# Gathered attention regrouped: paired score products, early division, stationary values

**Trace summary.** One profiled execution on the slowest core, in us unless ns is written; L12 is line 12 of the kernel. 1 busy time (PEld: TensorE's weight loads), 2 busy tenths in 40 slices (PEclk: granted clock), 3 DMA queues, 4 the chain that ended last, 5 costly groups with the idle time before them and its releaser, 6 DMA issues. The chain is left out here.

```text
span 5162.2 us, 77232 instructions
## 1 busy us (share of the span) xinstructions
PE 4411.3 (85%) x27192; PEld 2722.3 (53%) x27192; DVE 3055.0 (59%) x6178; ACT 2560.2 (50%) x5404; POOL 1282.5 (25%) x1361
## 2 busy tenths in 40 slices
PE   3799999898989999999889999999988506999998
PEld 1355555455555555555455555555554305888887
DVE  4665666656665665656665656665563355666666
ACT  0455555555555555555555555555556332444443
POOL 1122222222222222222222222222212102444443
PEclk7899999999999999999999999999999758999998
DMA  3211111111211111211122111112100002222221
GB/s 110 82 60 63 58 58 58 63 64 61 64 59 58 59 59 63 67 58 58 62 67 66 59 63 58 58 59 65 60 26 17 14 0 64 72 72 72 72 72 58
DMA packets 192660, 307.37 MB, mean 60 GB/s; under 512 B 40416, under 2 KB 80288, under 8 KB 192288
## 3 DMA queue, kind: packets, MB, share of 16 engines
q1 hardware_dynamic: 192288, 302.48, 18.2%
HBM read 182.52 MB, written 117.70 MB: 58 GB/s over the span
## 5 line engine op out<-in xcount | busy, mean ns | idle before, releaser
L634 DVE TENSOR_REDUCE nmax<-PS 128x2 f32<-128x1024 f32 x1024 | 1252.9, 1224 | 836.9 <-PE PS L888 829.3
L536 ACT ACTIVATE probs<-PS 128x1024 f32<-128x1024 f32 x1024 | 1050.5, 1026 | 691.7 <-PE PS L875 686.5
L875 PE MATMUL PS<-qs,ks 50*128 50x512 f32 x2048 | 528.2, 512 | 158.4 <-ACT probs L536 157.6
L888 PE MATMUL PS<-ks,qs 48*128 48x512 f32 x2048 | 448.7, 433 | 189.7 <-DVE nmax L634 170.8
L510 POOL TENSOR_TENSOR pl_own<-pl_own,recl 128x768 f32<-128x768 f32 x192 | 281.6, 1467 | 1317.6 <-DVE recl L696 1317.6
L742 PE MATMUL PS<-probs,vx 128*17 128x512 f32 x4096 | 551.5, 611 | 0.0
L875 PEld LDWEIGHTS PS<-qs,ks 50*128 50x128 f32 x2048 | 195.7, 188 | 495.6 <-issue 256.7
L552 ACT ACTIVATE pl_own<-PS,nml 128x256 f32<-128x256 f32 (+1 forms) x768 | 333.6, 446 | 135.0 <-DVE nml L645 69.5
L888 PEld LDWEIGHTS PS<-ks,qs 48*128 48x128 f32 x2048 | 206.7, 198 | 228.9 <-DVE nmax L634 201.6
L839 PE MATMUL PS<-ident,pl_own 128*128 128x128 f32 x1344 | 245.0, 302 | 50.2 <-ACT xn L552 28.9
L1229 ACT ACTIVATE ph<-PS,nmh 128x257 f32<-128x257 f32 x256 | 118.3, 475 | 313.8 <-DVE nmh L1260 313.8
(11 more groups left out here) (231 smaller groups left out, 9029.7 us busy)
## 6 DMA issues: line engine op xcount, KB each, us to landing
parts_d<-parts SPq DMA_DIRECT2D x256, 256.0 KB, 2.0
qs<-parts_d SPq DMA_DIRECT2D x768, 64.0 KB, 2.2
ks<-parts_d SPq DMA_DIRECT2D x768, 64.0 KB, 2.2
xT_s<-in_xT_dram SPq DMA_DIRECT2D x32, 512.0 KB, 3.6
xn<-in_x_dram SPq DMA_DIRECT2D x32, 512.0 KB, 3.6
norm_d<-xn SPq DMA_DIRECT2D x32, 512.0 KB, 2.6
light_d<-x SPq DMA_DIRECT2D x32, 512.0 KB, 2.9
norm<-norm_d SPq DMA_DIRECT2D x32, 512.0 KB, 4.8
```

The source lines that it names most:

```text
L536: nc.scalar.activation(probs[:, 2 * (n % 3):2 * (n % 3) + 2, :], PS[:, 2:4, :], ACT.Exp).then_inc(s_p, 1)
L634: nc.vector.reduce_max(top[:, u // 2 % 4, u % 2, :], PS[:, 0:2, :], AX.X, negate=True).then_inc(s_max, 1)
L875: ins = nc.tensor.matmul(PS[:, 2 + a, :], ks[par][rows, slot, t * P:(t + 1) * P], qs[par][rows, slot, :], start=True, stop=True)
L888: ins = nc.tensor.matmul(PS[:, a, :], qs[1 - par][rows, slot, t * P:(t + 1) * P], ks[1 - par][rows, slot, :], start=True, stop=True)
```

**Starting point.**

| what | value |
|---|---|
| median of three runs | 5180.89 us |
| the profiled execution: time, span | 5163.9 us, 5162.2 us |
| TensorE, VectorE, ScalarE busy in the span | 85%, 59%, 50% |
| one phase of the gathered attention (first score product to the next phase's) | 4809.31 to 4835.27 us |
| VectorE busy from 4600 to 4900 us | 202.65 us |
| exponentials of a head, ScalarE L1229 | 475 ns |
| high part of a key tile, ScalarE L1213; low part, VectorE L1285 | 591 ns; 692 ns |
| one-hot of 128x256 numbers from SBUF, VectorE L1313 | 346 ns |
| one of the four output operations, VectorE L1340 | 497 ns |
| maximum of a head, VectorE L1260 | 418 ns |
| transposed exponentials of a head taken out, ScalarE L1233 | 383 ns |

**Computes.**

```python
k = concatenate([null_k, k], axis=2); v = concatenate([null_v, v * scores], axis=2)
sim = einsum('bhid,bhjd->bhij', q, k) * SCALE      # 128 queries x 257 keys
attn = softmax(sim, axis=-1)
o = einsum('bhij,bhjd->bhid', attn, v)
heavy = o.transpose(0, 2, 1, 3).reshape(b, -1, H * DH) @ Wout.T
out = out.at[br, iq].set(heavy * sq[..., None])    # the other rows: null_q
return out + light
```

**Patch.** The scores of two heads are issued as a pair, their products alternating between the upper and the lower 64 rows. ScalarE's exponential also writes its sum. After the tiles of each odd step VectorE takes the reciprocal of two sums and multiplies the two heads' exponentials by it in place, and writes the null key's share into a small matrix. A tile T holds the four transposes of two heads. A tile O holds two heads, the values stationary and the transposed probabilities moving, so that the output comes out already transposed; its high and low parts are taken from it directly. The null values times the output weights are computed once at the start, and one product with the transposed null shares opens hv. The last T, O and nT of a sequence are done in the next phase. The output's transposes and the division on it are gone, and three pieces of VectorE's work stand one step later.

```diff
 HEAVY_TILES = (
-    ("ga 0 gather", "S 0 heads", "S 1 heads", "skv 0 gather", "ga 1 gather", "T 0 heads", "S 2 heads"),
-    ("T 1 heads", "S 3 heads", "O 0 heads", "oT 0 final"),
-    ("T 2 heads", "S 4 heads", "q 0 gather", "O 1 heads", "hv 0 final"),
-    ("T 3 heads", "S 5 heads", "k 0 gather", "O 2 heads"),
-    ("T 4 heads", "S 6 heads", "sc 0 final", "O 3 heads", "sc 1 final"),
-    ("T 5 heads", "S 7 heads", "k 1 gather", "O 4 heads"),
-    ("T 6 heads", "v 0 gather", "O 5 heads"),
-    ("T 7 heads", "O 6 heads", "v 1 gather", "O 7 heads"),
+    ("S 0 heads", "S 1 heads", "T 3 final", "ga 0 gather"),
+    ("O 3 final", "nT 0 final", "skv 0 gather", "ga 1 gather"),
+    ("S 2 heads", "S 3 heads", "T 0 heads", "q 0 gather"),
+    ("hv 0 final", "O 0 heads", "k 0 gather"),
+    ("S 4 heads", "S 5 heads", "T 1 heads", "sc 0 final"),
+    ("O 1 heads", "sc 1 final", "k 1 gather"),
+    ("S 6 heads", "S 7 heads", "T 2 heads", "v 0 gather"),
+    ("O 2 heads", "v 1 gather"),
 )
 HEAVY_TAKEN_BY = {"S": BY_ACT, "T": BY_ACT, "O": BY_DVE, "ga": BY_DVE, "skv": BY_DVE, "q": BY_DVE, "k": BY_DVE,
-                  "v": BY_ACT, "oT": BY_DVE, "hv": BY_DVE, "sc": BY_DVE}
-HEAVY_SPLIT = ("ga", "q", "k", "oT", "hv")
+                  "v": BY_ACT, "nT": BY_ACT, "hv": BY_DVE, "sc": BY_DVE}
+HEAVY_SPLIT = ("ga", "q", "k", "O", "hv")
...
-            nq_b = sb3("nq_b", [P, E]); nv_b = sb3("nv_b", [P, H2, W2H])
+            nq_b = sb3("nq_b", [P, E]); nv_col = sb3("nv_col", [P, M2]); nv_blk = sb3("nv_blk", [P, M2, P]); nw = sb3("nw", [P, E])
...
-                    dve.wait_ge(h_zero, 1)
+                    nc.vector.memset(nv_blk[:, :, :], 0.0).then_inc(h_zero, 1)
+                    nc.vector.memset(pn[:, :, :], 0.0).then_inc(h_zero, 1)
+                    dve.wait_ge(h_zero, 3)
                     dve.wait_ge(h_w, 16 * 7)
+                    for m in range(M2):
+                        for a in range(2):
+                            nc.vector.tensor_copy(nv_blk[D2 * a:D2 * (a + 1), m, 2 * m + a:2 * m + a + 1],
+                                                  nv_col[D2 * a:D2 * (a + 1), m:m + 1]).then_inc(h_blk, 1)
...
+                    dve.wait_ge(h_nw, 1)
+                    nc.vector.tensor_copy(nw[:, :], PS[:, 2, 0:E])
+
+                @block.tensor
+                def _(pe):
+                    pe.wait_ge(h_w, 16 * 7)
+                    pe.wait_ge(h_blk, H2)
+                    for m in range(M2):
+                        ins = nc.tensor.matmul(PS[:, 2, 0:E], nv_blk[:, m, :], w_in[2][:, m, :], start=m == 0, stop=m == M2 - 1)
+                    ins.then_inc(h_nw, 1)
...
-                                        elif kind == "oT":
-                                            ins = nc.scalar.activation(oaT[:, HI, :, :].rearrange("p m s -> p (m s)"), b, ACT.Copy)
+                                        elif kind == "O":
+                                            ins = nc.scalar.activation(oaT[:, HI, n, :], b[:, 0:NQ], ACT.Copy)
...
                                     if kind == "S":
                                         act.wait_ge(h_max, H2 * before(f, "heads") + n + 1)
                                         if n >= 4:
-                                            act.wait_ge(*taken(f, "O", n - 4))
+                                            act.wait_ge(h_full, full(f, "T", n // 2 - 2))
                                         elif had(f, "heads"):
-                                            act.wait_ge(*taken(f - 1, "O", n + 4))
-                                        ins = nc.scalar.activation(ph[:, n % 4, :], b[:, 0:NKV + 1], ACT.Exp, bias=nmh[:, n:n + 1])
+                                            act.wait_ge(h_full, full(f - 1, "T", 2) if n < 2 else full(f, "T", 3))
+                                        ins = nc.scalar.activation(ph[:, n % 4, :], b[:, 0:NKV + 1], ACT.Exp, bias=nmh[:, n:n + 1],
+                                                                   accum_out=sumh[:, n:n + 1])
                                     else:
                                         act.wait_ge(h_full, full(f, kind, n))
                                     if kind == "T":
-                                        ins = nc.scalar.activation(pTh[:, n % 4, :], b[:, 0:NKV], ACT.Copy)
+                                        ins = nc.scalar.activation(pTh[:, n % 2, :], b, ACT.Copy)
+                                    elif kind == "nT":
+                                        ins = nc.scalar.activation(pnT[:, :], b[:, 0:NQ], ACT.Copy)
                                     elif kind == "v":
                                         act.wait_ge(*taken(f, "skv"))
-                                        ins = nc.scalar.activation(vh[:, 1 - par, n, :, 0:D2], b.rearrange("p (h d) -> p h d", d=D2),
-                                                                   ACT.Copy, scale=skv[:, n:n + 1])
+                                        ins = nc.scalar.activation(vh[:, 1 - par, n, :], b, ACT.Copy, scale=skv[:, n:n + 1])
                                     ins.then_inc(h_act, 1)
...
                                     if kind == "O":
-
-                                        ins = nc.vector.scalar_tensor_tensor(out=ou[:, n, :], in0=nv_b[:, n, :],
-                                                                             scalar=ph[:, n % 4, NKV:NKV + 1], in1=b[:, 0:W2H],
-                                                                             op0=ALU.mult, op1=ALU.add)
+                                        dve.wait_ge(h_hi, high(f, kind, n))
+                                        ins = nc.vector.tensor_tensor(oaT[:, LO, n, :], b[:, 0:NQ], oaT[:, HI, n, :], ALU.subtract)
...
+                                if "heads" in has and m % 2:
+
+                                    j = m // 2
+                                    done, pair = before(f, "heads"), slice(2 * j, 2 * j + 2)
+                                    dve.wait_ge(*taken(f, "S", 2 * j + 1))
+                                    link(nc.vector.reciprocal(rech[:, pair], sumh[:, pair]))
+                                    slots = slice(2 * (j % 2), 2 * (j % 2) + 2)
+                                    for r in range(2):
+                                        nc.vector.tensor_scalar(ph[:, slots.start + r, 0:NKV], ph[:, slots.start + r, 0:NKV],
+                                                                rech[:, 2 * j + r:2 * j + r + 1], None, ALU.mult).then_inc(h_div, 1)
+                                    if done > 1:
+                                        dve.wait_ge(h_full, full(f - 1, "nT", 0))
+                                    nc.vector.tensor_tensor(pn[:, par, pair], ph[:, slots, NKV:NKV + 1].rearrange("p h a -> p (h a)"),
+                                                            rech[:, pair], ALU.mult).then_inc(h_div, 1)
...
-                                if "final" in has and m == 4:
+                                if "final" in has and m == 5:
...
-                                if "heads" in has and m == 5:
+                                if "heads" in has and m == 6:
...
-                                if "final" in has and m == 6:
+                                if "final" in has and m == 7:
...
-                            if "heads" in has:
-                                dve.wait_ge(*taken(f, "O", 7))
-                                link(nc.vector.reciprocal(rech[:, :], ou[:, :, D2]))
-                                nc.vector.tensor_tensor(oa[:, :].rearrange("p (h d) -> p h d", d=D2), ou[:, :, 0:D2],
-                                                        rech[:, :].rearrange("p (h a) -> p h a", a=1).broadcast_to([P, H2, D2]),
-                                                        ALU.mult).then_inc(h_oa, 1)
...
                                     if kind == "S":
+                                        if n % 2:
+                                            continue
+                                        if place >= 7:
+                                            pe.wait_ge(*at_place(place - 7))
                                         if n == 0 and had(f, "gather"):
                                             pe.wait_ge(*taken(f - 1, "q"))
                                             pe.wait_ge(*taken(f - 1, "k", 1))
-                                        r = D2 * (n % 2)
-                                        ins = product(b[:, 0:NKV + 2], lambda part: qh[r:r + D2, par, part, n // 2, :],
-                                                      lambda part: kh[r:r + D2, par, part, n // 2, :], True, True)
+                                        into = (b, bank(f, kind, n + 1))
+                                        for step_, (of_q, of_k) in enumerate(((LO, HI), (HI, LO), (HI, HI))):
+                                            for r in range(2):
+                                                ins = nc.tensor.matmul(into[r][:, 0:NKV + 2], qh[D2 * r:D2 * r + D2, par, of_q, n // 2, :],
```

(51 more changed lines are left out.)

**Outcome.** The kernel now needs 8.7% more time.

The kernel got slower: 5626.83 us (median of 4 runs, 5621.99 to 5638.72) against 5177.94 us before, a ratio of 1.0871 with a 95% interval of 1.0844 to 1.0898. The profiled execution spans 5623.8 us; before 5162.2 us.

What follows compares the result with a forecast made beforehand. TensorE was taken as the limit of the gathered attention, with latency the limit after the change. Saving 4.5 us against 8 - 1.2 us of waits was written as 80 to 160 us over 32 sequences, likeliest +120: 5300 us, range 5120 to 5420.

Steps and rivals of the forecast that it cites:

- 4.5 us saved: Gathered attention, TensorE: the gain taken per sequence, within an estimate of 3.5 to 5 us less work.
- 8 - 1.2 us of waits added: Gathered attention: new TensorE waits taken as 8 us per sequence, less the 1.2 us it already waited.
- TensorE's saving: Gathered attention, per sequence: cheaper paired scores, value products and grouped transposes, less a null product; 3.5 to 5 us.
- the chain from the last tile through low part and division: Transposes wait for VectorE's division after the odd step: about 2.3 us, 0.7 covered, some 1.6 at three of four pairs.
- the value products wait behind exponentials: Gathered attention: ScalarE takes exponentials ahead of the transposes; value products wait about 2 us more, up to three times.
- some will overlap, so I take 8: Gathered attention: waits placed one after another come to about 10 us per sequence, cut to 8 for overlap.
- strongest way to the other side: In-order waits overlap with queued products and come to 3 us only; nearly all TensorE's saving kept, about 5100 us.

**Why the prediction was right in its direction and wrong in its size.**

The prediction was 5300 us in a range of 5120 to 5420. The kernel took 5626.83 us, so the direction was right and the size wrong: 449 us more than before instead of about 120, and outside the range. The largest step that failed is that it kept TensorE's products at the duration they had before; its clock fell, and that cost 7.4 us of a phase.

**Main cause.** The change put the division of a pair's exponentials between scores and transposes, and in an order in which each engine reaches what TensorE needs too late. VectorE divided only after it had taken out the last tile of the odd step; ScalarE took out the transposed probabilities only after two exponentials, whose maxima stood behind VectorE's statistics, one-hots or output. TensorE sat idle 11.0 us of a phase of 40.9, against 1.2 of 25.9 before, and its clock fell from 0.99 of full speed to 0.74. With the division moved to the head of the step the kernel took 5314.94 us; with the transposes ahead of the scores as well 5121.25 us, the same instructions in another order. That is 506 us less, and below the 5177.94 us from before the change.

**The account of one phase**, 15.0 us longer: idle time +9.8 us; TensorE's busy time +5.2 us, which is 2.2 us less work at the full clock (22.5 against 24.7) and 7.4 us more (29.9 against 22.5) because the same work ran in part at the lower clock. The 22.5 us are those of the kernel with division and transposes moved, whose clock is 1.00. The prediction's terms, 4.5 us saved and 8 - 1.2 us of waits added, come to +2.3 us a phase. The other 12.7 us are 7.4 of the clock, 3.0 of waits (11.0 for 8) and 2.3 of the saving (2.2 for 4.5).

**Its sums.** Those +2.3 us a phase make 74 us in 32 sequences, not the 80 to 160, likeliest 120, that it wrote. And its parts of TensorE's saving, scores from 6.7 to 3, values from 4.6 to 2.5, transposes 1, less 0.5 for the null product, come to 6.3 us, not to 3.5 to 5.

**Right: the chain from the last tile through low part and division.** The transposes of a pair wait for its division, and VectorE divides only when the last tile of the step has been taken out. The prediction had a wait of about 1.6 us for this at three of four pairs. Measured were 1.82 and 1.81 us behind the two key tiles and 3.21 us behind the gathered tile, 6.8 us a phase. The first two are the sum that was made; the third is longer because of GpSimd (below).

**Right in place, too large in size: the value products wait behind exponentials.** Forecast were about 2 us up to three times; in one phase 1.97, 0.95 and 0.74 us were measured, 3.9 us on the mean (the 0.95 us ended with VectorE's sums, the other two with ScalarE's copy of the transposed probabilities).

**Too low: "some will overlap, so I take 8".** The waits placed one after another had come to about 10 us, and 11.0 us of idle time were measured. That the 10 came near is in part luck: the transposes waited 6.8 us, not three times 1.6, and the value products 3.9, not about 6. With GpSimd's two long operations made into shorter copies TensorE was idle 9.3 us of a phase of 37.3, still more than 8. The discount had no row behind it. It took 3 us a phase, some 90 us of the kernel, out of the forecast. The prediction's strongest way to the other side, waits of only 3 us and about 5100 us, is what the reordered kernel came close to, with 1.9 us of idle time in 24.4 and 5121.25 us.

**Missing: the clock.** The forecast kept TensorE's products at the duration of the rows before. The granted clock from 4600 to 4900 us was 0.99 before and 0.74 after, and it sat at 0.50 for several microseconds behind most groups of waits, which cost 7.4 us of a phase. When the waits were filled with 42 useless products of the identity, the clock rose to 0.97 and the kernel took 5501.84 us, 125 us less. The trace before has one such place in these 300 us: behind waits of 1.21 and 0.35 us near 4803 the clock was 0.50 from 4805 to 4807 us, value projections started every 0.43 us instead of 0.23, and the phase took 27.8 us instead of 25.9. In the other phases the first of these waits was 0.82 to 0.86 us, and the clock stayed at 1.00. So the rows before had the price of a low stretch, 1.9 us, and that waits came ahead of it, but not how often longer waits would bring it on. The Trainium skill, TensorE: Matmul & The Clock Gate, section "HAM oscillation — how this bites in real kernels", describes a kernel whose bursts each start at the low clock because of the waits between them. The trace agrees in part: the burst behind the wait of 3.21 us began at 0.50, where the clock had stood already ahead of that wait, but behind the wait of 1.97 us TensorE worked at 1.00 for another 2 us before the clock fell.

**Missing: GpSimd beside VectorE.** The two divisions were priced at some 0.35 us each by the one-hot's shape, which is their median (354 ns). But those of the first pair ran beside GpSimd's subtraction of 2.34 us and took 2.48 us together, and the four output operations ran beside its addition of 2.38 us and took 3.7 us instead of 1.74. With both made into copies of 1.04 us the kernel took 5519.82 us, 107 us less, 3.6 us a phase. The Trainium skill, GPSIMD Engine Reference, section "Specifications", says that GpSimd's SBUF interfaces are shared with VectorE and that they contend when VectorE reads two inputs from SBUF or runs in a mode that uses both ports. The trace agrees that they contend, with 2216 ns for one division against a median of 354. A division reads one tile and a column of scalars; in which mode VectorE ran it no run shows.

**Mis-sized: what TensorE saves.** The prediction had 3.5 to 5 us a phase and took 4.5; the reordered kernel shows 2.2 us. The scores were the largest error, the value products the next. The three score groups of 42.0, 30.5 and 30.3 us were added to 6.7 us a phase, but a group's busy time holds time in which instructions of the other groups run too. From TensorE's timeline before:

```profile
4809.31 0.39 PE L196 MATMUL PS<-kh,qh 64*128 64x258 f32 x2
...
4809.87 1.05 PE L1386 MATMUL PS<-scol,oh 128*128 128x2 f32 x8
...
4822.02 0.56 PE L1373 MATMUL PS<-vh,pTh 128*128 128x65 f32 x4
4822.41 0.39 PE L1367 MATMUL PS<-ident,ph 128*128 128x128 f32 x2
4822.73 0.38 PE L196 MATMUL PS<-kh,qh 64*128 64x258 f32 x1
...
4823.28 0.75 PE L1421 MATMUL PS<-hv,ohT 128*128 128x256 f32 x4
```

By the starts, a head's three score products took 0.55 us (4822.73 to 4823.28). But heads 0 and 1, which already stood next to each other in the list before, took 0.56 us together (4809.31 to 4809.87). So the scores cost seven such stretches, 3.9 us a phase. After the change each of the four pairs takes 0.55 us (4805.56 to 4806.11), 2.2 us a phase: the saving is 1.7 us and not 3.7. The value products of a head took about 0.39 us (4822.02 to 4822.41), 3.1 us a phase, and after the change those of a pair take 0.59 us at the full clock, 2.4 us a phase: a saving of 0.7 us and not 2.1.

**What stays open.** The three causes do not add. The low clock follows from the waits, and the blocking lengthens them: moving the division alone gave 312 us, filling the waits 125 and shortening GpSimd's operations 107, and division and transposes moved together 506 us. Both moves also took VectorE's divisions or output operations away from GpSimd's long operations (the longest output operation fell from 2562 to 565 ns with both), so a part of the 506 us is less blocking and not the order by itself; how large a part no run separates.

**What to carry to other kernels.**

Where TensorE is the limit with 1 us of idle time in a phase, a new step between two of its products is priced by its place in each engine's order, not by its duration: here the same instructions took 5626.83 us in one order and 5121.25 us in another. Put what TensorE will wait for ahead of everything on its engine that it does not need, count the waits at full length unless a row shows an overlap, and then price TensorE's work behind them at the lower clock too. Look at what another engine will run beside a moved operation. Take an engine's cost from the starts of its instructions and not from a sum of groups that overlap.

**What the runs showed of the hardware.**

- Filling TensorE's waits with useless products raised its granted clock from 0.74 to 0.97 and shortened the kernel by 125 us.
- A wait of 1.97 us was followed by a granted clock of 0.50, and it fell only about 2 us after the wait, while TensorE was busy again. Before the change, one phase with a first wait of 1.21 us was followed by 0.50, while phases with 0.82 to 0.86 us kept 1.00.
- A float32 TENSOR_SCALAR of VectorE on SBUF is held while some operations of GpSimd run: TENSOR_TENSOR (0.62 us became 2.48 us for two divisions) and a copy (1.16 us for two), but not the TENSOR_SCALAR that makes the base (1.74 us for four output operations beside it). Why that one does not hold it was not tried.
- Score products of 64 rows in the two row halves run at the same time: the six of a pair take 0.55 us, as long as the three of one head alone. They did so before the change too, for the one pair of heads that stood side by side (0.56 us).
